# Order of TensorE's work in the heads stage: value mixing in every second step, products of the shared bank right behind the scores

### What does this kernel compute?

```python
def gat_layer(x, graph, W, b):
    h = x @ W
    s = jnp.einsum('bnd,bmd->bnm', h, h) * graph
    s = jnp.where(s == 0.0, NEG_INF, s)
    a = jax.nn.softmax(s, axis=2)
    return jnp.einsum('bnm,bmd->bnd', a, h) + b
heads = jax.vmap(lambda W, b: gat_layer(flow_x, graph, W, b))(Wh, bh)
H, B, N, D = heads.shape
cat = jnp.moveaxis(heads, 0, 2).reshape(B, N, H * D)
x = jax.nn.leaky_relu(cat, negative_slope=0.01)
out = gat_layer(x, graph, W_out, b_out)
```

### What was edited?

The eight quarters of the mixing move from one in each step to two in each of the steps 1, 3, 5 and 7. The small products of the shared bank stand ahead of the mixing, directly behind the scores, and their order becomes spread, make_u, head_out, make_u, spread, head_out, project, in steps 0, 1, 2, 3, 4, 6 and 7. ACT and DVE read the bank at other places of their loops: `u_part` in ACT's steps 2 and 4 (before 3 and 4), `add_bias` in step 3 behind the exponents and in step 7 (before 2 and 6, ahead of them), the mid-pass `keep_sum` behind the exponents of its step rather than ahead; `u_low` ahead of DVE's multiplications 4 and 6 (before 6 and 7), `normalise` ahead of 3 and 7 (before 4 and 8).

```diff
--- before.py
+++ after.py
@@ -983,8 +983,8 @@
 
 
                 USES = 7
-                SPREAD, CAT = (0, 4), (1, 5)
-                U, PROJ = (2, 3), 6
+                SPREAD, CAT = (0, 4), (2, 5)
+                U, PROJ = (1, 3), 6
                 PER_BATCH = 2 + USES * H
 
                 def base(b, i, s):
@@ -1060,19 +1060,20 @@
                                         att.scores(pe, s, xx, j + 3, g + 3)
                                     else:
                                         att.scores(pe, 1 - s, xx_next, j - 5, g + 3)
-                                    if j < 4:
-                                        att.mix_values(pe, 1 - s, 1, j, 2 * p, T * p - 1)
-                                    else:
-                                        if j == 4:
-                                            pe.wait_ge(values_ok, p + 1)
-                                        att.mix_values(pe, s, 0, j - 4, 2 * p + 1, T * p + 3)
-                                    if j in SPREAD:
+                                    if j in (0, 4):
                                         spread(pe, p, at, j // 4)
-                                    elif j in CAT:
+                                    elif j in (1, 3):
+                                        make_u(pe, at + U[j // 2], j // 2, xx_next, p + 2)
+                                    elif j in (2, 6):
                                         head_out(pe, p, at, j // 4)
-                                    elif j in U:
-                                        make_u(pe, at + j, j - 2, xx_next, p + 2)
-                                    elif j == 7:
+                                    for quarter in (j % 4 - 1, j % 4) if j % 2 else ():
+                                        if j < 4:
+                                            att.mix_values(pe, 1 - s, 1, quarter, 2 * p, T * p - 1)
+                                        else:
+                                            if quarter == 0:
+                                                pe.wait_ge(values_ok, p + 1)
+                                            att.mix_values(pe, s, 0, quarter, 2 * p + 1, T * p + 3)
+                                    if j == 7:
                                         project(pe, p, at, w_now[:, HID + 2:])
 
                     p, at = PASSES, xx_use(B)
@@ -1129,18 +1130,20 @@
                                 at = base(b, i, s)
                                 for j in range(T):
                                     g = T * p + j
-                                    if j in (3, 4):
-                                        u_part(a, at + U[j - 3], 1 - s, j - 3)
+                                    if j in (2, 4):
+                                        u_part(a, at + U[j // 2 - 1], 1 - s, j // 2 - 1)
+                                    if j == 7:
+                                        add_bias(a, p, at + CAT[1], 1)
+                                    if j == 1:
+
+                                        nc.scalar.activation(att.values[:, s], act[:, :, b, :], ACT.Copy)\
+                                            .then_inc(values_ok, 1)
+                                    att.exponents(a, s if j < T - 1 else 1 - s, (j + 1) % T, g + 1)
+                                    if j == 3:
+                                        add_bias(a, p, at + CAT[0], 0)
                                     if j == 4:
                                         a.wait_ge(misc_used, at + SPREAD[0] + 2)
                                         keep_sum(a, 2 * p)
-                                    if j in (2, 6):
-                                        add_bias(a, p, at + CAT[j // 4], j // 4)
-                                    if j == 1:
-
-                                        nc.scalar.activation(att.values[:, s], act[:, :, b, :], ACT.Copy)\
-                                            .then_inc(values_ok, 1)
-                                    att.exponents(a, s if j < T - 1 else 1 - s, (j + 1) % T, g + 1)
                                     att.keep_turned(a, j, g, 2 * p + j // 4)
                                 a.wait_ge(misc_used, at + SPREAD[1] + 2)
                                 keep_sum(a, 2 * p + 1)
@@ -1275,11 +1278,11 @@
                                 at = base(b, i, s)
                                 for j in range(2, T + 2):
                                     g = T * p + j
-                                    if j == 4:
+                                    if j == 3:
                                         normalise(v, p, at + SPREAD[0], 0)
-                                    if j in (6, 7):
-                                        u_low(v, 2 * p + j - 3, 1 - s, j - 6)
-                                    if j == 8:
+                                    if j in (4, 6):
+                                        u_low(v, 2 * p + j // 2 + 1, 1 - s, j // 2 - 2)
+                                    if j == 7:
                                         normalise(v, p, at + SPREAD[1], 1)
                                     att.multiply(v, j % T, g)
                                     att.mask(v, s if j <= T else 1 - s, (j - 1) % T, g - 1)
```

More of the change, by code:

```diff
@@ L1131, in _ @@
                                     g = T * p + j
-                                    if j in (3, 4):
-                                        u_part(a, at + U[j - 3], 1 - s, j - 3)
-                                    if j == 4:
-                                        a.wait_ge(misc_used, at + SPREAD[0] + 2)
-                                        keep_sum(a, 2 * p)
-                                    if j in (2, 6):
-                                        add_bias(a, p, at + CAT[j // 4], j // 4)
+                                    if j in (2, 4):
+                                        u_part(a, at + U[j // 2 - 1], 1 - s, j // 2 - 1)
+                                    if j == 7:
+                                        add_bias(a, p, at + CAT[1], 1)
                                     if j == 1:
@@ L1143, in _ @@
                                     att.exponents(a, s if j < T - 1 else 1 - s, (j + 1) % T, g + 1)
+                                    if j == 3:
+                                        add_bias(a, p, at + CAT[0], 0)
+                                    if j == 4:
+                                        a.wait_ge(misc_used, at + SPREAD[0] + 2)
+                                        keep_sum(a, 2 * p)
                                     att.keep_turned(a, j, g, 2 * p + j // 4)
```

### What does the profiler show before the change?

How to read it: one execution, slowest core, us unless ns; L and a number is a source line. 1 busy time by engine, 2 the same in 40 slices (tenths; PEclk the granted TensorE clock), 3 DMA queues, 4 the chain that set the end, 5 groups by cost and what they waited for, 6 DMA issues and landing times. The chain is left out here.

```text
span 2907.0 us, 45246 instructions
## 1 busy us (share of the span) xinstructions
PE 2639.0 (91%) x13002; PEld 1585.2 (55%) x13002; DVE 2372.0 (82%) x3670; ACT 1923.5 (66%) x3422; POOL 874.7 (30%) x907
## 2 busy tenths in 40 slices
PE   5989956899899999999989999999998998899588
PEld 4855535455555555555545555555555554555377
DVE  4267765799899899989989989998998996899822
ACT  4321142588788778878878878887887886677543
POOL 1000010444444344444434444443444444000100
PEclk9989978899999999999999999999999998899899
DMA  4000000000000000000000000000000000000001
GB/s 104 0 15 0 0 0 0 1 0 0 0 0 0 0 0 0 0 0 0 0 0 0 0 0 0 0 0 0 0 0 0 0 0 0 1 0 0 0 0 29
DMA packets 26301, 11.05 MB, mean 4 GB/s; under 512 B 23704, under 2 KB 25248, under 8 KB 26272
## 3 DMA queue, kind: packets, MB, share of 16 engines
q1 hardware_dynamic: 26272, 10.69, 1.6%
HBM read 8.59 MB, written 2.10 MB: 4 GB/s over the span
## 5 line engine op out<-in xcount | busy, mean ns | idle before, releaser
L937 ACT ACTIVATE scoreh<-scoreh,lowh 128x1024 f32<-128x1024 f32 x513 | 590.4, 1151 | 265.6 <-DVE lowh L924 257.3
L914 DVE TENSOR_TENSOR scoreh<-s_psh,adjs 128x1024 f32<-128x1024 f32 x514 | 627.0, 1220 | 99.6 <-PE s_psh L884 94.8
L924 DVE CUSTOM_DVE_ANT_0 scoreh<-scoreh,zeroh 128x1024 f32<-128x1024 f32 x513 | 689.3, 1344 | 0.0
L894 PEld LDWEIGHTS turnedh<-ident,scoreh 128*128 128x128 f32 x4096 | 469.7, 141 | 260.0 <-ACT prob_th L947 183.3
L894 PE MATMUL turnedh<-ident,scoreh 128*128 128x128 f32 x4096 | 544.3, 276 | 49.0 <-ACT prob_th L947 49.0
L904 PE MATMUL o_psh<-prob_th,valuesh 128*64 128x512 f32 x2064 | 557.8, 619 | 0.0
L947 ACT ACTIVATE prob_th<-turnedh 128x512 f32<-128x512 f32 x1024 | 546.0, 584 | 0.0
L883 PE MATMUL s_psh<-xx_hh,uh 128*128 (+1 forms) x1030 | 452.6, 439 | 1.4 <-DVE uh L1243 1.4
L884 PE MATMUL s_psh<-xx_lh,uh 128*128 (+1 forms) x1030 | 407.5, 396 | 0.0
L919 DVE TENSOR_SCALAR zeroh<-scoreh 128x1024 f32<-128x1024 f32 x514 | 363.9, 708 | 0.1
L1167 POOL TENSOR_TENSOR diag<-ident,rinv_split 128x512 fp32r<-128x512 f32 x260 | 272.8, 1071 | 18.6
(11 more groups left out here) (202 smaller groups left out, 3920.3 us busy)
## 6 DMA issues: line engine op xcount, KB each, us to landing
adjs<-in_adj SPq DMA_DIRECT2D x8, 512.0 KB, 7.2
res<-in_x SPq DMA_DIRECT2D x8, 256.0 KB, 4.9
out<-res SPq DMA_DIRECT2D x8, 256.0 KB, 2.6
w_heads<-in_L_gnn_Wh SPq DMA_DIRECT2D x2, 256.0 KB
w_rows<-in_L_gnn_weight SPq DMA_DIRECT2D x1, 512.0 KB, 4.8
w_rows<-in_L_gnn_weight SPq DMA_DIRECT2D x2, 256.0 KB, 5.6
wh_rows<-in_L_gnn_Wh SPq DMA_DIRECT2D x1, 256.0 KB
w_heads<-in_L_gnn_W_out SPq DMA_DIRECT2D x1, 256.0 KB
```

What stands on the lines that cost most here:

```text
L894: ins = nc.tensor.transpose(self.turned[k][:, m * P:(m + 1) * P], self.score[:, j % 4, c:c + P], ident[:])
L914: nc.vector.tensor_tensor(self.score[:, j % 4, :], self.s_ps[j % 2][:], adjs[:, j, :], ALU.mult)\
L924: nc.vector.tensor_tensor_reduce(self.score[:, j % 4, :], self.score[:, j % 4, :], self.zero[:, j % 2, :], 1.0, 3.0e38, ALU.add, ALU.min, ...
L937: nc.scalar.activation(self.score[:, j % 4, :], self.score[:, j % 4, :], ACT.Exp, scale=-1.0, bias=self.low[:, slot, j:j + 1], accum_out=s ...
```

### How long did it take before?

| | |
|---|---|
| median of 3 runs | 2909.33 us (2907.47 to 2915.54) |
| the profiled execution's own time | 2909.11 us |
| its span | 2907.0 us |
| mean granted TensorE clock | 0.964 of full speed |
| PE busy | 2639.0 us, 91% of the span |
| DVE busy | 2372.0 us, 82% |
| ACT busy | 1923.5 us, 66% |
| POOL busy | 874.7 us, 30% |

### What was predicted before the run?

The prediction took DVE's waits to bound the kernel: 9 us of new waits less 1.5 us of old ones, 7.5 us a pass over 64 passes, near 470 us, giving 3380 us, range 3190 to 3490.

### Faster or slower?

The edit cost 15.2% of the run time.

The changed kernel takes 3354.3 us (median of 4 runs, 3345.55 to 3359.0) against 2912.43 us for the kernel before, measured beside it. The ratio is 1.152, with a 95% interval from 1.1483 to 1.1558: 442 us slower, inside the predicted range. One of the four runs of the kernel before was a slow one, 3055.47 us, and the ratio leaves it out; the median of the other three is 2909.33 us.

What follows compares the result with a forecast made beforehand.

Steps and rivals of the forecast that it cites:

- DVE sets the pace once it waits for more than 1.5 us a pass: Heads stage: DVE runs just behind PE, waiting 1.5 us a pass for scores; any new DVE wait above that adds time.
- From multiplication 3 to 4 the chain is 6.2 us long, from 5 to 6 it is 7.6 us: DVE's steps up to each `u_low`: multiply to `u_low` runs serially, 6.2 us; the second also holds `add_bias`, 7.6 us.
- In them 2.6 and 4.0 us are lost: DVE's loss in the two serial chains: 2.6 us beside about 3.6 of own work, and 4.0 us in the second.
- The second `normalise` costs 1.4 us, the first 1 to 1.5 us: Ahead of multiplication 7, `normalise` awaits `keep_sum`: 1.4 us lost; the first awaits a later spread: 1 to 1.5 us.
- The old 1.5 us of waits a pass disappear: DVE's existing waits for scores, 1.5 us a pass, were subtracted from the new losses.
- Together 7.5 us a pass, 470 us: Sum over DVE's waits: 9 us less 1.5 us of old waits, 7.5 us a pass, 64 passes, near 470 us.
- The switches saved on PE lie off the path: PE's fewer switches between fp32 and fp32r products, estimated near 1 us a pass, would not shorten the time.
- A lower granted clock would add: PE's new gaps could lower its granted clock, adding to the forecast loss; no size given.

### Why the prediction of 3380 us was right, and where its sum was not

The main cause of the 442 us is that DVE and ACT read the shared PSUM bank one or two steps too early. What DVE reads there is then not ready, and DVE, ACT and DVE again work one after the other instead of side by side. Moving only two small DVE operations (`u_low`) one step earlier in the kernel before cost 314 us, with 309.1 us of waits for ACT's copy; the same waits come to 308.9 us in the changed kernel. From the other end, with PE's new order untouched, three readers of the changed kernel (`u_low`, the second `normalise`, the first `add_bias`) were put back behind what feeds them, and it went from 3354 to 3044 us: 310 us.

The remaining 129 us have no single shown cause. In that kernel the first `normalise`, still one multiplication early, waits 128.5 us for its spread, against 10.4 us in the kernel before. Both its place and PE's later spread can make that wait, and no run put this reader back alone. Two parts of PE's new order cost 118 us (pairs of quarters alone) and 127 us (small products ahead of the mixing alone) in the kernel before, and they don't add up. The third part, the new order of the products in the bank, was never measured by itself.

Point by point:

- **DVE sets the pace once it waits for more than 1.5 us a pass.** Right. DVE's idle time rose by 301 us ahead of `u_low` (8.0 to 308.9) and by 194 us ahead of `normalise` (10.4 to 204.1), and fell by 59 us ahead of the multiplications (99.6 to 40.6). Together with 13 us more of DVE's busy time that is 449 us, against 450 us by which the span grew.
- **From multiplication 3 to 4 the chain is 6.2 us long, from 5 to 6 it is 7.6 us.** Right: 5.93 and 7.45 us in a pass after.
- **In them 2.6 and 4.0 us are lost.** Too much, above all in the first. DVE idled for 1.32 and 3.67 us in that pass, and over the run the two waits come to 89.0 and 219.9 us, 1.4 and 3.4 us a pass. In the first stretch DVE's own work is not 3.6 us but 4.61 (5.93 less 1.32): `u_low` itself belongs to it, and the search for zeros took 1.52 us there and not 0.69, while GpSimd was building its diagonals. The chain is no longer for that, but more of it is covered by work.
- **The second `normalise` costs 1.4 us, the first 1 to 1.5 us.** The second is right: 85.8 us, 1.3 a pass, of which 61.1 us are the chain over the exponents and `keep_sum`, and the rest a late spread in 16 passes. The first is low: 118.2 us, of which 10.4 us were there before, so 1.7 us a pass.
- **The old 1.5 us of waits a pass disappear.** Only in part: 59 us over 64 passes, 0.9 us.
- **Together 7.5 us a pass, 470 us.** Measured 442 us, 6.9 us a pass (64 passes of 7.5 us would be 480). Waits forecast at 9.0 to 9.5 us a pass came to 7.8, and 0.9 us of old waits went instead of 1.5. These errors cancel in part, and that share of the closeness is luck.
- **The switches saved on PE lie off the path.** Right that no gain shows, but this step passed over what the order costs. It saw PE's order only through a late spread, at 1 to 1.5 us a pass (64 to 96 us), and so put nearly the whole loss on the readers, where putting three of them back returned 310 us. The saving is small too: with the small product behind the scores and a single quarter, a step of PE with a `make_u` took 3.43 us from transposition to transposition instead of 3.47 (medians of the steps without a wait, 700 to 2000 us). Either of two parts of the new order, the pairs and the small products moved ahead, costs about 120 us by itself. The expectations for single parts of the change repeated this: they gave 2880 to 2950 us for the pairs alone (measured 3033) and 2870 to 2920 us for the small products first (measured 3038). The two traces agree on the reason. A quarter of mixing seldom waits, so it filled the time until the bank was released or ACT had copied. Once it stands behind the product that waits, or leaves the step, that time is empty: with the small products moved ahead, PE's waits for `o_norm` ahead of `head_out` went from 4.2 to 46.2 us in a stretch of 1300 us, and DVE's waits for scores from 94.8 to 215.7 us over the run.
- **A lower granted clock would add.** It fell from 0.99 to 0.94 between 900 and 1800 us. No run separated its price, but the trace of the changed kernel allows an estimate. In 16 passes the second `normalise` waits for a late spread, and in each of them the pair of quarters before it has matrix products of 1.12 us, not 0.64. Passes of one batch without it lie 35.6 us apart (the second `normalise` starts at 669.5, 705.1 and 740.7 us). Across two with the slow pair, from 559.3 to 669.5 us, three passes took 110.2 us, 3.4 us more than three of 35.6. For 16 such passes that is an estimated 27 us of the 442.

### What carries over to other kernels?

For every cross-engine hand-over write down how many loop steps lie between the last operation that feeds it and the place where the in-order engine reads it; a reader moved one step nearer can turn two overlapping engines into a series. It then costs the length of the chain less the engine's own work beside it, each time (2.72 and 2.07 us in a pass with `u_low` alone moved), and not its own 0.7 us. Put work that waits for nothing directly ahead of work that waits for something; ordering by data type or in larger groups gained tenths of a microsecond or less here (3.43 for 3.47 us a step; a pair of quarters 1.94 us, two single ones 1.08 each) and gave that filler away. When a change has several parts, take out one suspected chain and look at which wait takes its place before adding up: here, with the waits of 309 us at `u_low` removed, the waits for scores rose by 153 us and the kernel gained only 121.

### What did the runs show of the hardware?

GpSimd and DVE slow one another. In one pass of the kernel after GpSimd worked at its two diagonals from 1206.40 to 1209.42 us (3.02 us; 2.04 us in the kernel before). From its timeline:

```profile
1206.40 3.02 POOL L1170 TENSOR_TENSOR diag<-ident,rinv_split 128x512 fp32r<-128x512 f32 x2
```

DVE's search for zeros started at 1208.46 and took 1.52 us instead of 0.69, so it ended 0.56 us after GpSimd did. The 0.56 us are most of what the search takes alone, as if it had hardly begun while GpSimd ran; a lock that is waited for fits this better than two operations sharing a rate, though it is read from one place, and GpSimd's spans are rough. The Trainium skill, in "SBUF — State Buffer", section "SBUF: two separate sides", says that DVE and GpSimd share a pair of ports, which a GpSimd operation, or a DVE operation in a two-port mode or with two SBUF inputs, holds for a whole instruction while the other is blocked. The trace agrees, with 1.52 us for 0.69 on DVE and 3.02 for 2.04 on GpSimd; whether the search ran in a two-port mode it does not show. Over the run the search for zeros went from 708 to 833 ns and the masking from 1344 to 1244 ns, 64 us more and 51 us less. Which DVE operation is hit depends on where GpSimd's work falls, and the sum need not stay the same: with `u_low` and the second `normalise` later in the changed kernel, the two together were busy for 1162 us, against 1053 in the kernel before and 1066 in the changed one.

In the pass shown, TensorE's clock fell to the lower of its two levels behind a long wait of PE. Length of the stretch, busy time of PE (x instructions), granted clock, DMA share and GB/s of the kernel after in four stretches:

```profile
1210.00:1216.00 6.00, 2.92 (x14) 1.00 0.00 0
1216.00:1218.00 2.00, 1.80 (x11) 0.89 0.00 0
1218.00:1224.00 6.00, 5.00 (x12) 0.50 0.00 0
1224.00:1230.00 6.00, 5.95 (x34) 0.97 0.00 0
```

The pair of quarters in the third stretch:

```profile
1220.90 3.65 PE L904 MATMUL o_psh<-prob_th,valuesh 128*64 128x512 f32 x8
```

PE had stood idle for 2.94 us ahead of the transposition at 1216.20 us; in the third stretch the clock is 0.50, which is 1.2 GHz, and the pair took 3.65 us, where the next one, at 1229.02 us, took 1.94. The Trainium skill, in "TensorE: Matmul & The Clock Gate", section "Part 1: The HAM clock gate", has the same two levels, with the lower as what an idle PE falls back to; the stretches agree.
